# Attention scores with 128 + 64 contraction rows, in rounds of two steps

### What is the reference?

```python
qkv = einsum('bchw,oc->bohw', x, w_qkv) + b_qkv        # then a depthwise 3x3 convolution
q, k, v = split(qkv, 3)                                # each (b, 4 heads, 48, 4096)
q = _l2norm(q, axis=2); k = _l2norm(k, axis=2)
attn = softmax(einsum('bhdn,bhdm->bhnm', q, k) * temperature)
out = einsum('bhnm,bhdm->bhdn', attn, v)               # then a projection
```

### Which lines change?

The 192 contraction rows of a score are laid out anew. A first tile of 128 rows holds k_hi (48), k_lo (48) and the first 32 channels of k_hi, against q_hi, q_hi and the first 32 channels of q_lo. The other 64 rows (the last 16 channels of k_hi and all of k_lo, against q_lo) are a second tile, present twice in SBUF: at partitions 0 to 63 for the first 512 queries of the unit, at 64 to 127 for the other 512. So a step has two matmuls of 128 rows, one for each half, and two of 64 rows, one in each row tile. Steps go in rounds of two: TensorE issues the four full matmuls of two steps, then their four rest matmuls, then the weighing of the two steps before. The tile of exponentials has four buffers in place of three. A new head is loaded by 15 transfers in place of 7, another unit of the same head by 7 in place of 4. To make room in layer 1's projection, `vt` and `inv_b` share one tile, with one more wait.

```diff
--- before.py
+++ after.py
@@ -32,6 +32,9 @@
 PADW = W + 2
 QSCALE = 64.0
 VROW = 64
+PBUFS = 4
+MIXED = 128 - 2 * HD
+REST = 64
 CHAN = 32
 NPER = 128 // CHAN
 NGRP = NST // NPER
@@ -569,10 +572,12 @@
         self.dv = pick("v").rearrange("a h p t c -> (a h) p t c")
         self.do = pick("o").rearrange("a c l -> (a c) l")
         self.dden = pick("den").rearrange("a h l -> (a h) l")
-        self.k = ph.sb("k", [2 * HD, self.kv_bufs, L], F16)
+        self.k = ph.sb("k", [128, self.kv_bufs, L], F16)
+        self.k_rest = ph.sb("k_rest", [128, self.kv_bufs, L], F16)
         self.v = ph.sb("v", [128, self.kv_bufs, KT, VROW])
-        self.q = ph.sb("q", [2 * HD, self.q_bufs, 2, TC], F16)
-        self.p = ph.sb("p", [128, 3, TC])
+        self.q = ph.sb("q", [128, self.q_bufs, TC], F16)
+        self.q_rest = ph.sb("q_rest", [128, self.q_bufs, BANK], F16)
+        self.p = ph.sb("p", [128, PBUFS, TC])
         self.o = ph.sb("o", [VROW + HD + 1, o_bufs, BANK])
         self.s_ps = ph.ps("s", [128, s_bufs, TC])
         self.o_ps = ph.ps("o", [128, o_bufs, BANK])
@@ -590,19 +595,30 @@
 
     def need(self, i):
 
-        return sum(16 * (7 if self.new_head(j) else 4) for j in range(i % 2, i + 1, 2))
+        return sum(16 * (15 if self.new_head(j) else 7) for j in range(i % 2, i + 1, 2))
 
     def load(self, sp, i):
         rows, col, kv, qb = self.unit(i)
         sem = self.loaded[i % 2]
         if i >= 2:
             sp.wait_ge(self.pv_done, KT * (i - 1))
+        first = slice(rows.start, rows.start + MIXED)
+        last = slice(rows.start + MIXED, rows.stop)
+        if self.new_head(i):
+            sp.dma_start(self.k[0:HD, kv, :], self.dk[0, rows, :]).then_inc(sem, 16)
+            sp.dma_start(self.k[HD:2 * HD, kv, :], self.dk[1, rows, :]).then_inc(sem, 16)
+            sp.dma_start(self.k[2 * HD:128, kv, :], self.dk[0, first, :]).then_inc(sem, 16)
+        sp.dma_start(self.q[0:HD, qb, :], self.dq[0, rows, ds(col, TC)]).then_inc(sem, 16)
+        sp.dma_start(self.q[HD:2 * HD, qb, :], self.dq[0, rows, ds(col, TC)]).then_inc(sem, 16)
+        sp.dma_start(self.q[2 * HD:128, qb, :], self.dq[1, first, ds(col, TC)]).then_inc(sem, 16)
         for half in range(2):
-            dst = slice(half * HD, (half + 1) * HD)
+            top, cols = half * REST, ds(col + half * BANK, BANK)
+            mid = top + HD - MIXED
             if self.new_head(i):
-                sp.dma_start(self.k[dst, kv, :], self.dk[half, rows, :]).then_inc(sem, 16)
-            for part in range(2):
-                sp.dma_start(self.q[dst, qb, part, :], self.dq[part, rows, ds(col, TC)]).then_inc(sem, 16)
+                sp.dma_start(self.k_rest[top:mid, kv, :], self.dk[0, last, :]).then_inc(sem, 16)
+                sp.dma_start(self.k_rest[mid:top + REST, kv, :], self.dk[1, rows, :]).then_inc(sem, 16)
+            sp.dma_start(self.q_rest[top:mid, qb, :], self.dq[1, last, cols]).then_inc(sem, 16)
+            sp.dma_start(self.q_rest[mid:top + REST, qb, :], self.dq[1, rows, cols]).then_inc(sem, 16)
         if self.new_head(i):
             sp.dma_start(self.v[:, kv, :, 0:HD], self.dv[self.units[i][0]]).then_inc(sem, 16)
 
@@ -632,14 +648,22 @@
         _, _, kv, qb = self.unit(i)
         if t == 0:
             pe.wait_ge(self.loaded[i % 2], self.need(i))
-        if g >= self.s_bufs:
-            pe.wait_ge(self.p_ready, g - self.s_bufs + 1)
-        for half in range(2):
-            cols = slice(half * BANK, (half + 1) * BANK)
-            for part in range(2):
-                mm = pe.matmul(self.s_ps[:, g % self.s_bufs, cols], self.k[:, kv, t * 128:(t + 1) * 128],
-                               self.q[:, qb, part, cols], start=(part == 0), stop=(part == 1))
-        mm.then_inc(self.s_ready, 1)
+        for n in range(g, g + 2):
+            keys = slice(n % KT * 128, (n % KT + 1) * 128)
+            if n >= self.s_bufs:
+                pe.wait_ge(self.p_ready, n - self.s_bufs + 1)
+            for half in range(2):
+                cols = slice(half * BANK, (half + 1) * BANK)
+                pe.matmul(self.s_ps[:, n % self.s_bufs, cols], self.k[:, kv, keys], self.q[:, qb, cols],
+                          start=True, stop=False)
+        for n in range(g, g + 2):
+            keys = slice(n % KT * 128, (n % KT + 1) * 128)
+            for half in range(2):
+                cols = slice(half * BANK, (half + 1) * BANK)
+                rows = slice(half * REST, (half + 1) * REST)
+                mm = pe.matmul(self.s_ps[:, n % self.s_bufs, cols], self.k_rest[rows, kv, keys], self.q_rest[rows, qb, :],
+                               start=False, stop=True)
+            mm.then_inc(self.s_ready, 1)
 
     def weigh(self, pe, g):
 
@@ -652,15 +676,17 @@
             pe.wait_ge(self.o_ready, i - self.o_bufs + 1)
         for half in range(2):
             mm = pe.matmul(self.o_ps[half * VROW:(half + 1) * VROW, i % self.o_bufs, :], self.v[:, kv, t, :],
-                           self.p[:, g % 3, half * BANK:(half + 1) * BANK], start=(t == 0), stop=(t == KT - 1))
+                           self.p[:, g % PBUFS, half * BANK:(half + 1) * BANK], start=(t == 0), stop=(t == KT - 1))
         mm.then_inc(self.pv_done, 1)
 
     def tensor(self, pe, g):
 
-        self.scores(pe, g)
-        if g >= 2:
-            self.weigh(pe, g - 2)
-        if g == self.steps - 1:
+        if g % 2 == 0:
+            self.scores(pe, g)
+            if g >= 2:
+                self.weigh(pe, g - 2)
+                self.weigh(pe, g - 1)
+        elif g == self.steps - 1:
             self.weigh(pe, g - 1)
             self.weigh(pe, g)
 
@@ -668,9 +694,9 @@
 
         h = self.units[g // KT][0]
         act.wait_ge(self.s_ready, g + 1)
-        if g >= 3:
-            act.wait_ge(self.pv_done, g - 2)
-        act.activation(self.p[:, g % 3, :], self.s_ps[:, g % self.s_bufs, :], ACT.Exp,
+        if g >= PBUFS:
+            act.wait_ge(self.pv_done, g - PBUFS + 1)
+        act.activation(self.p[:, g % PBUFS, :], self.s_ps[:, g % self.s_bufs, :], ACT.Exp,
                        bias=self.keep["temp"][:, 1, h:h + 1], scale=self.keep["temp"][:, 0, h:h + 1]
                        ).then_inc(self.p_ready, 1)
 
@@ -1128,10 +1154,11 @@
         pad = ph.sb("pad", [CB, 2, PADW, PADW])
         qkv = ph.sb("qkv", [CB, 2, L])
         sq = ph.sb("sq", [CB, 2, TC])
-        vt = ph.sb("vt", [128, 2, KT, HD])
+        wide = ph.sb("wide", [128, L])
         hi = ph.sb("hi", [CB, L], F16)
         lo = ph.sb("lo", [CB, L], F16)
-        inv_b = ph.sb("inv_b", [CB, L])
+        inv_b = wide[0:CB, :]
+        vt = wide[:, 0:2 * KT * HD].rearrange("p (h t c) -> p h t c", h=2, t=KT)
         length = ph.sb("length", [128, 2 * KT])
         inv = ph.sb("inv", [128, 2 * KT])
         inv_t = ph.sb("inv_t", [2 * KT, 128])
@@ -1385,6 +1412,8 @@
                         unload_inverse(arg)
                 def unload_v(j, g):
                     t = tail_tile["turn", j, g]
+                    if j == 0 and g == 0:
+                        act.wait_ge(unit, 2 * NQK)
                     if j == 1 and g == 0:
                         act.wait_ge(vt_stored, 16)
                     act.wait_ge(tile_done, t + 1)
```

### What does the profiler show before the change?

One profiled execution on the slowest core, in us unless ns is written; L12 is line 12 of the kernel. 1 busy time (PEld: TensorE's weight loads), 2 busy tenths in 40 slices (PEclk: granted clock), 3 DMA queues, 4 the chain that ended last, 5 costly groups with the idle time before them and its releaser, 6 DMA issues. The chain is left out here.

```text
span 7894.4 us, 67587 instructions
## 1 busy us (share of the span) xinstructions
PE 6177.3 (78%) x23580; PEld 1875.8 (24%) x23580; DVE 5275.5 (67%) x4284; ACT 4228.8 (54%) x5332; POOL 2490.1 (32%) x832
## 2 busy tenths in 40 slices
PE   6222245569999879669999879669999879799998
PEld 2000013222222224222222224222222224222222
DVE  6799989767777788667777788667777788200001
ACT  4344301258877524258877524258877524366663
POOL 0688700026666200026666200026666200000000
PEclk8555566679999988779999988779999988899999
DMA  3555322254444312444444312444444312300002
GB/s 125 128 120 111 99 75 49 94 145 99 106 98 99 111 39 64 137 145 98 106 99 98 111 39 66 135 145 97 107 97 100 111 37 65 91 18 18 10 18 70
DMA packets 373096, 706.13 MB, mean 89 GB/s; under 512 B 133276, under 2 KB 135784, under 8 KB 355912
## 3 DMA queue, kind: packets, MB, share of 16 engines
q1 hardware_dynamic: 342688, 650.09, 33.8%
q10 hardware_dynamic: 30056, 51.61, 2.0%
HBM read 497.08 MB, written 204.47 MB: 89 GB/s over the span
## 5 line engine op out<-in xcount | busy, mean ns | idle before, releaser
L911 POOL TENSOR_TENSOR mix_dbu<-mix_du,mix_bm 128x1024 f32<-128x1024 f32 x768 | 2475.5, 3224 | 1385.8 <-DVE mix_h L925 1049.5
L673 ACT ACTIVATE mix_p<-mix_ps_s,keep_temp 128x1024 f32<-128x1024 f32 x1760 | 2117.4, 1203 | 991.8 <-PE mix_ps_s L640 953.1
L925 DVE TENSOR_TENSOR_SCAN mix_h<-mix_ps_da,mix_carry,mix_dbu 128x512 f32<-128x512 f32 x1344 | 1701.7, 1279 | 609.8 <-ACT mix_ps_da L884 570.8
L640 PE MATMUL mix_ps_s<-mix_q,mix_k 96*128 96x512 f16 x7040 | 1843.3, 385 | 194.2 <-DMA mix_v<-scratch_v 194.2
L654 PE MATMUL mix_ps_o<-mix_p,mix_v 128*64 128x512 f32 x7040 | 1903.3, 619 | 0.0
L884 ACT ACTIVATE mix_ps_da<-mix_delta,keep_a 128x512 f32<-128x512 f32 x1536 | 1051.5, 685 | 451.0 <-DVE mix_h L925 424.3
L640 PEld LDWEIGHTS mix_ps_s<-mix_q,mix_k 96*128 96x128 f16 x7040 | 548.5, 98 | 2061.0 <-issue 1224.5
L855 PE MATMUL mix_ps_y<-mix_hc,keep_fold 128*32 128x512 f32 x3072 | 489.0, 721 | 625.7 <-DVE mix_y L944 347.7
L935 DVE TENSOR_TENSOR mix_hc<-mix_h,mix_cm 128x1024 f32<-128x1024 f32 x768 | 923.1, 1202 | 0.0
L1438 DVE SCALAR_TENSOR_TENSOR l1pre_qkv<-l1pre_pad,keep_dw,l1pre_qkv 96x2048 f32<-96x2048 f32 x384 | 880.6, 2339 | 3.7
L693 DVE COPY mix_o<-mix_ps_o 113x512 f32<-113x512 f32 x16 | 11.1, 692 | 1033.0 <-PE mix_ps_o L654 1033.0
(11 more groups left out here) (166 smaller groups left out, 4297.3 us busy)
## 6 DMA issues: line engine op xcount, KB each, us to landing
mix_du<-scratch_du SPq DMA_DIRECT2D x384, 256.0 KB, 5.8
mix_delta<-scratch_delta SPq DMA_DIRECT2D x384, 256.0 KB, 8.7
mix_bm<-scratch_bc SPq DMA_DIRECT2D x128, 256.0 KB, 6.0
mix_cm<-scratch_bc SPq DMA_DIRECT2D x128, 256.0 KB, 9.9
scratch_u<-l0pre_u_conv SPq DMA_DIRECT2D x12, 2048.0 KB, 6.3
scratch_z<-l0pre_z_silu ACTq DMA_DIRECT2D x48, 512.0 KB, 3.8
mix_u<-scratch_u SPq DMA_DIRECT2D x96, 256.0 KB, 3.2
scratch_y<-mix_y SPq DMA_DIRECT2D x96, 256.0 KB, 3.4
```

Of the source, the lines that this page charges most:

```text
L640: mm = pe.matmul(self.s_ps[:, g % self.s_bufs, cols], self.k[:, kv, t * 128:(t + 1) * 128], self.q[:, qb, part, cols], start=(part == 0), ...
L673: act.activation(self.p[:, g % 3, :], self.s_ps[:, g % self.s_bufs, :], ACT.Exp, bias=self.keep["temp"][:, 1, h:h + 1], scale=self.keep["t ...
L911: pool.tensor_tensor(dbu[:, w % 3, :, :], du[:, i % 2, 2 * e:2 * e + 2, :], bm[:, c % 2, q:q + 1, :].to_broadcast([128, 2, SC]), ALU.mult) ...
L925: dve.tensor_tensor_scan(h[:, w % 2, k, :], da[:, s % 2, :], dbu[:, w % 3, k, :], first, ALU.mult, ALU.add).then_inc(h_ready, 1)
```

### How fast was the old version?

| what | value |
|---|---|
| median of three runs | 7896.45 us |
| profiled execution, its time and its span | 7896.15 us, 7894.4 us |
| PE / DVE / ACT / POOL busy, share of the span | 78% / 67% / 54% / 32% |
| score matmuls of the scan stages and the last stage (L640) | x7040, 385 ns mean, 1843.3 us busy |
| weighing matmuls there (L654) | x7040, 619 ns mean, 1903.3 us busy |
| exponentials there (L673) | x1760, 1203 ns mean, 2117.4 us busy |
| decays (L884) | x1536, 685 ns mean, 1051.5 us busy |
| one scan stage with attention (1760 to 2720 us): PE, DVE, ACT, POOL busy | 917.82, 722.82, 727.40, 584.53 us |
| the last attention stage (6780 to 7790 us): PE, ACT busy | 988.83, 600.37 us |
| granted TensorE clock in these two stretches | 0.98, 0.99 |

### What happened to the run time?

Run time went down by 4.4%.

The changed kernel takes 7561.26 us, the median of four runs (7548.64 to 7563.42), where the kernel before took 7900.66 us: ratio 0.9563, 95% interval 0.9552 to 0.9575, 339 us less. The forecast was 7550 us. The profiled execution has a span of 7561.6 us, 332.8 us under the 7894.4 us of before.

A forecast was written before the change was run, and what follows sets the result against it. The prediction took TensorE to set the pace where the change acts, with ScalarE becoming the limit beside the scan. Its sum was 7896 - 154 - 234 + 40 = about 7550 us, range 7430 to 7720.

The forecast's parts named there:

- The last stage: Attention steps paced by TensorE there: 1.68 us per step in place of 1.98, 512 x 0.30 = 154 us saved.
- Do row tiles run side by side?: Two half score passes may run side by side, inferred from column tiles; one pass of 0.24 us saved per step.
- The strongest way to the other side: Row tiles do not overlap, rounds lock TensorE and ScalarE beside the scan: 4.9 us rounds, about 8150 us; slower 0.06.
- The scan stage: Attention beside the scan: ScalarE becomes the limit, 842 us in place of 920, some 78 us per batch, 234 us together.
- a round of 4.05 us: Beside the scan, two steps take 2 x (1.20 + 0.68) us of exponentials and decays plus about 0.25 us handing over.
- Loads: A new head needs 15 transfers in place of 7: 10 us more for each of four stages, 40 us.
- The layers between are bound elsewhere: Layers between the scan stages and the last stage: not bound by what changes, so no saving counted.

### Why was the prediction right, and where its parts were not?

**The main cause.** The kernel went from 7900.66 to 7561.26 us because a round of two attention steps costs TensorE, which sets the pace, 3.37 us in place of 2 x 1.98 = 3.96. The order gives more of it than the saved pass: with the rounds of two alone, on the old four passes of 96 rows, the kernel took 7591.95 us, 315 us less than the 7906.65 us of before in that comparison; with the new 128 + 64 rows alone, step by step, it took 7732.38 us, 174 us less, with some 60 us more of waiting for the longer loads in it. The two do not add up to the whole, and the traces place the difference beside the scan: over the three scan stages the rounds alone save 194 us, the rows alone 138 us, both together 186 us. In the last stage they save 64.5, 56.0 and, together, 148.2 us.

**What a change of form costs.** TensorE's array is used in three forms here: with all its rows for the full scores, in two row tiles for the 64-row rests, in two column tiles for the weighing. A block is a run of passes of one form. Block lengths, from the start of one block to the start of the next on TensorE in the last stage, split into passes and a fixed part:

| block | short | long | per pass, the difference | fixed part |
|---|---|---|---|---|
| scores, 96 rows | 4 passes, 0.97 us (before) | 8 passes, 1.83 us (rounds alone) | 0.215 us | 0.11 us |
| full passes, 128 rows | 2 passes, 0.54 us (layout alone) | 4 passes, 0.97 us (after) | 0.215 us | 0.11 us |
| rest passes, 2 row tiles | 2 matmuls, 0.32 us (layout alone) | 4 matmuls, 0.535 us (after) | 0.215 us per pair | 0.10 us |
| weighing, column tiles | one step, 1.01 us (before) | two steps, 1.87 us (after) | 0.86 us per step | 0.15 us |

So each block pays 0.10 to 0.15 us once, about half of a pass or more. It is the change of form that this goes with and not a wait: the rest passes have no wait ahead of them and pay it, while the second step's wait inside the block of 8 passes leaves the passes 0.215 us apart. Nor is it the type: the full passes before the rests pay it too, float16 on both sides. The trace shows what goes with it. Within a block a weight load starts 0.21 us ahead of its matmul, behind the start of the pass before; the first load of a new form starts only with its block, though nothing that the profile shows holds it:

```profile
7003.24 0.11 PEld L664 LDWEIGHTS mix_ps_s<-mix_q_rest,mix_k_rest 64*128 64x128 f16 x4 [0.42 <-issue]
```

One such load takes 0.09 to 0.10 us, one of the weighing 0.13 to 0.14, about the fixed part of each block. So the fixed part looks like one weight load that cannot run ahead; this is read from the trace, and no run changes it by itself. The Trainium skill, in TensorEngine Tiling (Array Packing), Tiling Modes, Key Properties, states that changing the tiling mode drains TensorE. The trace agrees, with 0.10 to 0.15 us per block.

Rounds halve the blocks: 2 x (0.11 + 0.15) becomes 0.11 + 0.15, 0.26 us per round saved. The layout saves 2 x 0.215 = 0.43 us of passes and adds a third block of 0.10 us: 0.33 us. Together 0.59 us, and 3.96 - 3.37 is 0.59. Step by step the layout adds two such blocks, and its 0.43 us shrink to 0.22.

**The last stage: forecast 154 us less, measured 148.2.** The forecast was 1.68 us per step and the trace shows 1.69. The split inside was off, and the parts nearly cancel, which is luck: the forecast took 0.24 us for the pass, with the block's fixed part in it, and 0.06 for the halved changes, and the block lengths give 0.215 for the pass, 0.13 for the halved changes and 0.05 back for the third form, which the forecast did not charge.

**Do row tiles run side by side?** The forecast took it from column tiles, since no row of before had row tiles. They do: with both rests in one row tile the four rest passes took 0.96 us in place of 0.53, and the kernel 7946.87 us, slower than before (ratio 1.0049, 1.0032 to 1.0066). The strongest way to the other side that the prediction named, no overlap and rounds that lock TensorE and ScalarE, does lead there, but to 7947 and not to 8150 us: its scan stage takes 945.2 us, 2 us more than before and not 100. Within a pair the two matmuls start 3 to 4 ns apart in the trace. The Trainium skill's TensorEngine Tiling (Array Packing), Theoretical Speedup, gives up to twofold for a contraction of at most 64 rows. The trace agrees, 0.215 us for two passes in place of 0.43.

**The scan stage: forecast 78 us less per batch, measured 64.2, 60.4 and 61.3.** The forecast had ScalarE as the new limit, with two score buffers that make the next round wait for the last exponential, and a round of 4.05 us. That was half right. Timeline of the kernel after, at one round:

```profile
2004.11 1.19 ACT L699 ACTIVATE mix_p<-mix_ps_s,keep_temp 128x1024 f32<-128x1024 f32 x1
...
2005.19 0.68 ACT L910 ACTIVATE mix_ps_da<-mix_delta,keep_a 128x512 f32<-128x512 f32 x1
...
2005.35 0.60 PE L657 MATMUL mix_ps_s<-mix_q,mix_k 128*128 128x512 f16 x2 [0.48 <-ACT mix_p L699]
...
2005.89 0.60 PE L664 MATMUL mix_ps_s<-mix_q_rest,mix_k_rest 64*128 64x512 f16 x4
2006.32 1.21 ACT L699 ACTIVATE mix_p<-mix_ps_s,keep_temp 128x1024 f32<-128x1024 f32 x1 [0.44 <-PE mix_ps_s L664]
```

The exponential ends at 2005.30; only then do the second step's full passes start, and behind them stand the first step's rests, which release the next exponential at 2006.32. ScalarE itself is idle for 0.44 us in this loop: the limit is the loop, not ScalarE's work. With each step's rests put right behind its own full passes, ahead of the second step's wait, the stage went from 878.7 to 854.3 us, with TensorE busy for longer and ScalarE's work the same (727.8 and 727.2 us). The forecast's second miss was the folds. It took 4.05 us for every round. A round with a wait takes 3.93 to 4.03 us, but TensorE also has 96 fold sums of 1.0 us to do beside the 208 rounds: a round without a wait and one with, and the fold behind it, take 3.38 + 3.93 + 1.0 = 8.31 us or 4.16 per round where the forecast had 4.05. Of the 122 us by which TensorE's need falls in this stage (920 to 208 x 3.375 + 96 = 798), about half ended in waits (its idle time rose from 13.9 to 59.2 us, and a round that stops also restarts), and that is why the rounds alone, which need 866 us and wait for little, make the stage just as short (877.8 us).

**Loads: forecast 40 us more.** The waits of the first scores for their loads grew from 194.2 to 229.8 us over the four large stages, 35.6 us, about the size taken. Not foreseen were 22.2 us more ahead of the single unit in the stage after the scan (84.5 to 106.7 us over three batches).

**"The layers between are bound elsewhere" was wrong.** With the rounds alone the rest of a batch, outside the scan stage, fell from 832.4 to 818.0 us: the 96 attention steps there, 48 rounds of 0.26 us or 12.5 us, do count. In the whole change it fell to 830.2 us only, since the longer loads, some 16 us in a batch, take most of the gain back.

**A delay ahead of the attention.** The kernel after is 4.8 us late before its first attention begins. It is so from the first projection on, which ends at 211.5 us in place of 206.5, long before anything that the diff touches; layer 1's projection of the first batch, where one tile now serves the inverse lengths and v with one more wait, takes 305 us in both kernels. The kernel with the rounds alone is late there too (211.3 us), the one with each step's rests first is not (206.4 us), though both share the tile. So nothing here points to the shared tile; all six executions spread from 206.4 to 211.5 us at that point. The granted clock of the first 212 us was 0.87 and 0.86 in the two late executions and 0.89 in the one before and the one with each step's rests first; why it differs stays open.

The forecast was 348 us of saving, and the profiled executions differ by 332.8 us. That the sum held is partly luck, because its misses had both signs: 48 us too much over the three scan stages, 6 in the last stage, 22 of loads and 5 of the delay on one side; on the other 4 us of loads taken too high and, as an estimate, 61 us of unforeseen gain in the layers between. The 61 us are the 13.8 us by which the rests of the three batches shrank and the 47.4 us that the longer waits for loads took there.

### What carries over to other kernels?

Count the changes of the array's form between blocks on TensorE before counting passes: here a change cost 0.10 to 0.15 us against 0.215 us for a pass of 512 columns, and grouping the steps in twos, with every pass kept (315 us less), gave more than saving one of four score passes step by step (174 us less). Where a producer runs in rounds with as many buffers as steps in a round, as beside the scan here, let nothing that releases the consumer's first item stand behind the wait for the last buffer: the order that was best for TensorE alone (3.37 us per round) was not the best where ScalarE had other work between its exponentials (854.3 against 878.7 us).

### What did the runs show of the hardware that was not expected?

Two row tiles of 64 rows run side by side at full rate: 0.215 us for a pair of 512-column passes, as for one full pass of 128 rows. Their two matmuls start 3 to 4 ns apart. The fixed cost of a block was 0.11 us for full rows, 0.10 for row tiles and 0.15 for column tiles, and a wait inside a block that had ended in time cost nothing: the passes around it stayed 0.215 us apart. In the scan stage TensorE was idle for 878.65 - 819.49 = 59 us, and the granted clock of the stretch was still 1.00, the level of 2.4 GHz.
